# A transformer block on eight cores: transpositions moved from TensorE to the DMA queues, and projection rounds placed evenly

**Trace summary.** The page is one execution under the profiler, slowest core; times in us unless marked ns, Lnnn a source line. Parts: engine busy times, 40 slices in busy tenths (PEclk is TensorE's granted clock), DMA queues, the critical chain, the costliest instruction groups (busy, mean ns, idle before and its releaser), DMA issues.

```text
span 2897.9 us, 46768 instructions; the slowest of 8 cores (2881.7 to 2897.9 us)
## 1 busy us (share of the span) xinstructions
PE 2463.2 (85%) x15998; PEld 1182.2 (41%) x16130; DVE 1657.3 (57%) x2998; ACT 1132.2 (39%) x1315; POOL 605.5 (21%) x605
## 2 busy tenths in 40 slices
PE   4777777777676767776769999999999999999998
PEld 2333333343333333333324444444444444444444
DVE  4656565536656666653455556556556556566564
ACT  2366666764336656675322212212212222222221
POOL 3434443334334454431210000000000000000000
PEclk9998888659898888965889999999999999999999
DMA  4433333447214444454910000000000000000000
GB/s 123 110 108 121 123 104 105 141 144 220 85 70 139 129 141 125 129 184 149 292 63 15 30 15 30 30 15 30 27 18 30 22 23 30 17 28 30 15 23 22
DMA packets 83661, 235.82 MB, mean 81 GB/s; under 512 B 9192, under 2 KB 29672, under 8 KB 81896
## 3 DMA queue, kind: packets, MB, share of 16 engines
q1 hardware_dynamic: 73640, 197.17, 21.4%
q0 software_dynamic: 8064, 23.07, 2.8%
q10 hardware_dynamic: 1728, 12.58, 1.5%
HBM read 192.94 MB, written 46.14 MB: 83 GB/s over the span
## 4 chain that ended last, share of the span: by engine, by line
PE 66%; DVE 10%; issue 7%; ACT 7%; POOL 5%; DMA 3%; ACTq 1%; DVEq 1%; SPq 0%; POOLq 0%
PE pS L771 38%; PE pU L771 20%; ACT pball L365 6%; PE pT L771 5%; POOL statq L966 3%; PE pT L932 2%; DVE obt L514 2%; DMA s_x<-outst 1%; DVE zb L474 1%; DVE statq L467 1%; DVE bn L435 1%; POOL pball L1010 1%; DVE bn L436 1%; DVE msum L497 1%; DMA xin<-x_in 1%
## 5 line engine op out<-in xcount | busy, mean ns | idle before, releaser
L771 PE MATMUL pS<-w,xqT 128*128 128x512 fp8e4 x4096 | 917.5, 380 | 1.8 <-ACT xqT L410 1.4
L365 ACT ACTIVATE pball<-pS,cols 128x1024 bf16<-128x1024 f32 (+3 forms) x640 | 609.2, 986 | 199.2 <-PE pU L771 185.0
L401 ACT ACTIVATE slb<-pS,cols 128x512 f32<-128x512 f32 x256 | 175.9, 687 | 1049.7 <-PE pS L771 1049.7
L771 PEld LDWEIGHTS pS<-w,xqT 128*128 128x128 bf16 x4096 | 394.6, 98 | 451.2 <-issue 7.7
L616 DVE SCALAR_TENSOR_TENSOR tf<-pS,cols,slb 128x512 f32<-128x512 f32 x256 | 192.1, 750 | 496.8 <-ACT slb L401 485.3
L771 PE MATMUL pU<-w,tqT 128*128 128x512 fp8e4 x2048 | 447.2, 379 | 1.4 <-ACT tqT L406 1.4
L966 POOL TENSOR_TENSOR mv<-mv,nhalf 128x1 f32<-128x1 f32 x96 | 78.8, 821 | 1328.8 <-DVE mv L648 1096.4
L771 PE MATMUL pU<-vall,pball 128*128 128x65 bf16 x4352 | 284.1, 213 | 76.5 <-DVEq L518 38.8
L966 POOL TENSOR_TENSOR statq<-statq,nhalf 128x8 f32<-128x8 f32 x128 | 243.3, 1901 | 325.9 <-DVE statq L469 325.8
L771 PEld LDWEIGHTS pU<-w,tqT 128*128 128x128 bf16 x2048 | 200.3, 98 | 242.9 <-issue 1.5
L771 PEld LDWEIGHTS pU<-vall,pball 128*128 128x128 bf16 x4352 | 205.1, 109 | 224.4 <-issue 216.1
(11 more groups left out here) (111 smaller groups left out, 2289.5 us busy)
## 6 DMA issues: line engine op xcount, KB each, us to landing
wst<-wg SPq DMA_DIRECT2D x64, 512.0 KB, 5.1
wst<-wu SPq DMA_DIRECT2D x64, 512.0 KB, 4.4
wst<-wd SPq DMA_DIRECT2D x64, 512.0 KB, 4.6
xin<-x_in SPq DMA_DIRECT2D x32, 512.0 KB, 6.6
pw<-wqk SPq DMA_DIRECT2D x32, 512.0 KB, 4.4
xres<-x_in SPq DMA_DIRECT2D x32, 512.0 KB, 6.9
s_x<-outst POOLq DMA_DIRECT2D x32, 512.0 KB, 5.0
x1b<-s_x SPq DMA_DIRECT2D x32, 512.0 KB, 4.0
```

Source lines behind the costliest of these rows:

```text
L365: a.activation(heads(pbuf(N))[:, :, c0:512], heads(scb(N)[:])[:, :, c0:512], AF.Exp, bias=mbias, scale=1.0 / 64).then_inc(exp_a, 1)
L401: a.activation(slb[:, (n % 2) * 512:(n % 2 + 1) * 512], gub(n)[:, 0:512], AF.Silu, scale=sgate(t)).then_inc(si_a, 1)
L771: return t.matmul(out_ap, lhsT, rhs, start=start, stop=stop, tile_position=tp, skip_group_check=True)
```

**Starting point.**

| | us |
|---|---|
| time before, median of 3 runs (2900.86 to 2906.61) | 2905.3 |
| the profiled execution's own time | 2899.41 |
| its span on the slowest core (cores 2881.7 to 2897.9) | 2897.9 |
| TensorE busy | 2463.2 (85%) |
| VectorE busy | 1657.3 (57%) |
| ScalarE busy | 1132.2 (39%) |
| GpSimd busy | 605.5 (21%) |
| mean DMA rate | 81 GB/s |

**Task.**

```python
# x: (16, 2048, 1024) f32; 16 heads of 64; feed-forward width 4096
def attn(h):                               # h = layernorm(x)
    qk = (h @ W_qk / sqrt(1024)).reshape(b, l, 16, 128).transpose(0, 2, 1, 3)
    q, k = split(qk, 2, axis=-1)
    q, k = layernorm(q, q_scale, q_bias), layernorm(k, k_scale, k_bias)   # eps 1e-6
    v = heads(h @ W_v / 32)
    expA = exp(q @ k.T / 64) * tril(ones)
    return merge_heads(expA / expA.sum(-1) @ v) @ W_out / 32

def act_quant(x):                          # 8-bit steps for each token
    s = 127 / clip(max(abs(x), axis=-1), 1e-5)
    return clip(round(x * s), -128, 127) / s

def weight_quant(w):                       # -1, 0, 1 times one scale
    s = 1 / clip(mean(abs(w)), 1e-5)
    return clip(round(w * s), -1, 1) / s

def bitlinear(x, w): return act_quant(x) @ weight_quant(w).T
def ffn(h): return bitlinear(silu(bitlinear(h, w_gate)) * bitlinear(h, w_up), w_down)

x = x + layernorm(attn(layernorm(x)))
x = x + layernorm(ffn(layernorm(x)))
```

**Modification.** Every transposition leaves TensorE. SyncE issues DMAs with a transposing write instead, from SBUF to SBUF: the normed tile (`lntb` to `ln1a`), z (`zb` to `qkeven` or `qkodd`, where VectorE then applies scale and bias in place), O (four tiles at a time, into the space of `ln1a`, which now holds all 16 tiles of O), and the quantised tiles of the feed-forward stage (`xqb` to `xqT`, `tqb` in four parts to `tqT`). ScalarE's copies from PSUM go away with them. The order of the columns of W_qk changes on the host, so that z comes out of one transposition in the order wanted. The 48 projection rounds stand 16/3 slots apart instead of 5, each in four parts of two products instead of three parts, and their steps on ScalarE and VectorE come at other slots (VectorE's last step 13 slots behind the round instead of 9). The weight loads of the attention stage are issued three tiles earlier and their slots follow the new grid. The 12 loads of the quantised weights at the end of the second sequence are split into 4, 3 and 5; the last 5 go to the space of `ln1a` and are issued after the last output tile's copy.

```diff
-ROUNDS = [(d, r, (d - 1) * 2 * UP + 5 * r) for d in range(1, ND) for r in range(NT)]
+
+ROUNDS = [(1 + i // NT, i % NT, 16 * i // 3) for i in range((ND - 1) * NT)]
...
-    oT = lambda j: oTb[:, (j % 2) * 1024: (j % 2 + 1) * 1024]
+    oT = lambda j: ln1a[:, j * 1024: (j + 1) * 1024]
...
+    grid = [16 * i // 3 for i in range(60)]
+    extra = [i for i in range(48) if i % 2 == 0 or i % 12 == 11] + list(range(48, 58))
+    wtask = {b: k for k, b in enumerate(sorted([grid[i] + 5 for i in range(58)]
+                                               + [grid[i] + 8 for i in extra]))}
...
+        def turn_norm(k):
+
+            tt = k % NT
+            y.wait_ge(ln_v, k + 1)
+            dst = ln1a[:].rearrange("p (a x) -> p a x", x=2048)[:, :, tt * 128:(tt + 1) * 128]
+            y.dma_start(dst, lnt(tt), transpose=True).then_inc(d_lt[k % 2], 16)
+
+        def turn_z(R):
+
+            o = (R % NT) * 128
+            y.wait_ge(z_v, R + 1)
+            y.dma_start(qk(R // NT)[:].rearrange("p (j x) -> p j x", x=2048)[:, :, o:o + 128],
+                        zbuf(R), transpose=True).then_inc(d_z[R % 2], 16)
+
+        def turn_o(s, g):
+
+            y.wait_ge(ob_v, s * n_grp[NU] + n_grp[NU] - 3 + g)
+            for tt in range(4 * g, 4 * g + 4):
+                y.dma_start(oT(tt).rearrange("p (a x) -> p a x", x=128),
+                            obt[:, tt * 1024:(tt + 1) * 1024], transpose=True).then_inc(d_ot[g], 16)
+
+        def load_w(gi):
+
+            if gi % 96 == 0:
+                y.wait_ge(val_t, NT * (gi // 96 + 1))
+            if gi >= 4:
+                y.wait_ge(wused_v, gi - 3)
+            y.dma_start(wslot(gi), wtiles[gi % 96][1]).then_inc(d_w[gi % 4], 16)
...
+                y.wait_ge(op_t, NT)
+            turn_norm(s * NT)
+            turn_norm(s * NT + 1)
+            for tt in range(NT + 1):
+                if tt + 2 < NT:
+                    if tt + 4 < NT:
+                        load_x(s * NT + tt + 4)
+                    turn_norm(s * NT + tt + 2)
+                if tt:
+                    turn_z(rno(s, 0, tt - 1))
+                if tt + 2 in ptile:
+                    load_piece(s * 16 + ptile[tt + 2])
+            for i in range(3):
+                load_w(s * 96 + i)
             for V in range(NU + 1):
                 if V in wtask:
                     k = wtask[V]
-                    gi = s * 96 + k
-
-                    if k == 0:
-                        y.wait_ge(val_t, NT * (s + 1))
-                    if gi >= 4:
-                        y.wait_ge(wused_v, gi - 3)
-                    y.dma_start(wslot(gi), wtiles[k][1]).then_inc(d_w[gi % 4], 16)
+                    if k + 3 < 96:
+                        load_w(s * 96 + k + 3)
...
+                if V - 8 in round_at:
+                    turn_z(rno(s, *round_at[V - 8]))
...
+                if V and group_end[V - 1] and UNITS[V - 1][0] == NP - 1:
+                    g = UNITS[V - 1][1]
+                    if g == 0:
+
+                        y.wait_ge(pj_t, NT * ND * (s + 1))
+                    turn_o(s, g)
...
+        for T in range(-1, TT_ALL + 2):
+            if T >= 2:
+                k = T - 2
+                y.wait_ge(ep_v, k + 1)
+                y.dma_start(out_hbm[k * 128:(k + 1) * 128, :],
+                            outf[:, (k % 2) * 1024:(k % 2 + 1) * 1024]).then_inc(d_out[k % 2], 16)
+                if k + 4 < TT_ALL:
+                    y.dma_start(x1_(k), s_x1[(k + 4) * 128:(k + 5) * 128, :]).then_inc(d_x1[k % 4], 16)
+            if T + 1 < TT_ALL:
+
+                y.wait_ge(xq_v, T + 2)
+                if T >= 1:
+                    y.wait_ge(gu_t, 8 * T)
+                y.dma_start(xqT[:, (T + 1) % 2 * 1024:((T + 1) % 2 + 1) * 1024].rearrange(
+                    "p (c q) -> p c q", q=128), xqb[:], transpose=True).then_inc(d_xt, 16)
+            if 0 <= T < TT_ALL:
+                if T:
+                    y.wait_ge(dn_t, T)
+                for j in range(4):
+                    y.wait_ge(tq_v, 4 * T + j + 1)
+                    y.dma_start(tqT[:, j * 1024:(j + 1) * 1024].rearrange("p (c q) -> p c q", q=128),
+                                tqb[:, j * 1024:(j + 1) * 1024], transpose=True).then_inc(d_tt, 16)
...
+            for tt in range(NT):
+
                 k = s * NT + tt
-                if tt < NT:
-                    a.wait_ge(ot_t, k + 1)
-                    if tt >= 2:
-                        a.wait_ge(op_t, k - 1)
-                    a.copy(oT(tt), trb(tt)).then_inc(ot_a, 1)
-                if tt:
-
-                    k -= 1
-                    mv = mv2[:, (k % 2) * 8:(k % 2) * 8 + 8]
-                    a.wait_ge(nb_v, k + 1)
-                    if k >= 3:
-                        a.wait_ge(d_x1st[k % 3], 16 * (k // 3))
-                    a.activation(outst(k), scb(k)[:], AF.Identity, bias=mv[:, 4:5],
-                                 scale=mv[:, 3:4]).then_inc(on_a, 1)
-                if s == SEQ - 1 and tt == 1:
-
+                mv = mv2[:, (k % 2) * 8:(k % 2) * 8 + 8]
+                a.wait_ge(nb_v, k + 1)
+                if k >= 3:
+                    a.wait_ge(d_x1st[k % 3], 16 * (k // 3))
+                a.activation(outst(k), scb(k)[:], AF.Identity, bias=mv[:, 4:5],
+                             scale=mv[:, 3:4]).then_inc(on_a, 1)
+
+                if s == SEQ - 1 and tt == 0:
                     a.wait_ge(d_pst[0], 16 * 48)
                     a.wait_ge(d_pst[1], 16 * 48)
-                    for i in range(12):
-                        a.dma_start(w8[:, i * 8192:(i + 1) * 8192].bitcast(U8),
-                                    s_w8[:, i * 8192:(i + 1) * 8192]).then_inc(d_w8[i], 16)
-
-
-        n_tr = 0
-        for t in range(-1, TT_ALL + 1):
+                    for i in range(4):
+                        load_w8(i)
+                if s == SEQ - 1 and tt == 4:
+                    for i in range(9, 12):
+                        load_w8(i)
+        for i in range(4, 9):
+            load_w8(i)
...
-            both = qk(R // NT)[:].rearrange("p (c i t) -> p c i t", c=2, i=2)
-            v.wait_ge(zt_t, R + 1)
-            v.tensor_scalar(both[:, 0, :, o:o + 128], trb(R)[:, 0:256].rearrange("p (i t) -> p i t", i=2),
-                            sQ, bQ, ALU.mult, ALU.add)
-            v.tensor_scalar(both[:, 1, :, o:o + 128], trb(R)[:, 256:512].rearrange("p (i t) -> p i t", i=2),
-                            sK, bK, ALU.mult, ALU.add).then_inc(pj_v, 1)
+            both = qk(R // NT)[:].rearrange("p (c i t) -> p c i t", c=2, i=2)[:, :, :, o:o + 128]
+            v.wait_ge(d_z[R % 2], 16 * (R // 2 + 1))
+            v.tensor_scalar(both[:, 0], both[:, 0], sQ, bQ, ALU.mult, ALU.add)
+            v.tensor_scalar(both[:, 1], both[:, 1], sK, bK, ALU.mult, ALU.add).then_inc(pj_v, 1)
...
-                if V - 9 in round_at:
-                    qk_evac(rno(s, *round_at[V - 9]))
-                if V - 4 in round_at:
-                    z_stats(rno(s, *round_at[V - 4]))
-                if V in wtask and V % 5 == 4:
-                    (w_sum if s == 0 else w_round)(wtask[V])
+                if V - 13 in round_at:
+                    qk_evac(rno(s, *round_at[V - 13]))
+                if V - 5 in round_at:
+                    z_stats(rno(s, *round_at[V - 5]))
                 if V - 7 in round_at:
                     z_make(rno(s, *round_at[V - 7]))
                 if s == 1 and V - 1 in wtask:
                     w_clip(wtask[V - 1])
-                if V in wtask and V % 5 != 4:
+                if V in wtask:
...
-            for i, j in enumerate((0, 2, 1, 3)):
-                m = t.transpose(trb(R)[:, i * 128:(i + 1) * 128],
-                                zbuf(R)[:, j * 128:(j + 1) * 128], ident[:])
-            m.then_inc(zt_t, 1)
...
-                t.wait_ge(ln_a, s * NT + tt + 1)
+                t.wait_ge(d_lt[tt % 2], 16 * ((s * NT + tt) // 2 + 1))
...
-                for b, ics in ((V, range(0, 3)), (V - 1, range(3, 6)), (V - 2, range(6, 8))):
-                    if b in round_at:
-                        project(s, *round_at[b], ics)
-            t.wait_ge(ob_v, (s + 1) * n_grp[NU])
+                for part in range(4):
+                    if V - part in round_at:
+                        project(s, *round_at[V - part], range(2 * part, 2 * part + 2))
...
-            o_transpose(0)
             for tt in range(NT):
                 k = s * NT + tt
-                if tt + 1 < NT:
-                    o_transpose(tt + 1)
-                t.wait_ge(ot_a, k + 1)
-                if tt >= 2:
+                if tt % 4 == 0:
+                    t.wait_ge(d_ot[tt // 4], 64 * (s + 1))
+                if tt < 2:
+                    t.wait_ge(exp_a, NU * (s + 1))
...
-                if 1 <= T and n < 4:
-                    if n == 0:
-                        t.wait_ge(tq_v, 4 * T)
-                    if n_tr >= 2:
-                        t.wait_ge(tr_a, n_tr - 1)
-                    for j in range(8):
```

(133 more changed lines are left out.)

32 lines of the change are left out of this document (1 added, 31 removed).

**Effect.** Run time went down by 3.0%.

The changed kernel takes 2816.1 us (median of 4 runs, 2812.0 to 2825.9) against 2904.7 us before, a ratio of 0.9702 with a 95% interval of 0.9673 to 0.9730. In some executions the cores of one die run at a lower clock and take some per cent longer; those are left out of every ratio here. The profiled execution's span on its slowest core is 2817.1 us, against 2897.9.

What follows compares the result with a forecast made beforehand. The prediction took TensorE alone to bound the feed-forward stage, where the change gives most. It summed 72 + 16 + 20 - 15 = 93 us saved, so about 2812 us, range 2770 to 2960.

Steps and rivals of the forecast that it cites:

- The main cause: Feed-forward stage: TensorE alone sets the time, busy 1365 of 1377 us; the change removes five groups of transpositions a tile.
- The size of that term: Feed-forward stage: 2.25 us saved a tile of 43.67 us, 72 us over 32 tiles.
- window from 1521 us: Feed-forward stage as the forecast read it, 1521 us to the end: TensorE busy 1365 of 1377 us.
- The transposing DMAs stay hidden: Feed-forward stage: four 256 KB transfers fit under 27.6 us of gate/up pieces, 6.9 us each; DMA engines 7% busy.
- The rival of 9 us a transfer and 3080 us in all: Feed-forward: 256 KB takes about 9 us, tile 49.8 us, 196 us more, about 3080 us; chance of slower 0.25.
- The projection stages: Projection stages together with the waits for z: 20 us saved.
- The output projections: Output projection: VectorE and GpSimd's roots carry nearly as long a chain as TensorE; 0.5 us saved a tile, 16 us.
- 15 us given back: Losses from O's last DMAs, later loads for the feed-forward stage and more DMA beside weight streams: 15 us in all.
- the last group of O: Last group of O: nothing covers its transposing DMAs now; one part of a 15 us loss.
- The attention stages: Attention part: TensorE waits 64.5 us for z, 52.2 for O's copy, 19.0 for the normed tile; most will not come back.
- the spreading of the rounds: Projection rounds set further apart: counted as nothing.
- more DMA beside the weight streams: Added DMA traffic beside the weight streams: one part of a 15 us loss.

**Why the prediction was right in its sum, and where its terms were not.**

The forecast was 2812 us, by terms of 72, 16 and 20 us saved and 15 given back; 2816.1 us was measured.

- **The main cause.** TensorE alone set the time of the feed-forward stage, and each tile lost its five groups of eight transpositions. With only that stage's transpositions put back on TensorE, the changed kernel took a ratio of 0.9858 to before instead of 0.9702, and the stage 1422.9 us instead of 1366.9. These 56.0 us, less 13.4 us lost at its start, are about half of the gain. The projection stages and the output projections gave most of the rest.
- **The size of that term was off.** The forecast took 2.25 us for each of 32 tiles, 72 us. The tile went from 43.67 to 41.89 us, 1.78 less, and the stage from 1421.0 to 1366.9, 54.1 less. (The forecast's window from 1521 us leaves out the first tile; the stage starts at 1478 us, and TensorE was busy 1401 of its 1420 us.) The step that failed is that TensorE would still be the only limit. The chain of waits in a tile now leaves it for VectorE, whose steps for the next tile's input delay the product of a gate/up pair, and TensorE waited 13.2 us in 31 waits for it. The transpositions had stood between the pieces and given VectorE that time: with them back on TensorE the chain was TensorE's own again, and the tile 43.67 us.
- **The transposing DMAs stay hidden: right within the stage.** The forecast allowed 6.9 us for each 256 KB. From issue to landing the quantised products took 3.2 us in the median and 4.0 at most, and TensorE waited for one of this kind once, 7.8 us in the first tile, where it had waited 6.6 us before. The rival of 9 us a transfer and 3080 us in all is refuted. The Trainium skill (page "Advanced Engine Details and Errata", section "X-Bar Transpose (TRN2)") says that transposing DMAs are as fast as plain ones. In time to landing the trace agrees: 128 KB of z took 2.5 and 2.8 us in the median, and a plain store of 128 KB 2.4 us in the kernel before. In the work of the DMA engines it does not: they were busy 7% of the stage for 24 GB/s of plain traffic, and 16% more for the 30 GB/s that the transpositions added, nearly twice as much for each byte. The page "VectorE: DVE Perf Modes" of the Trainium skill (section "The three transpose paths") gives 1309 ns for a 128 x 128 block by DMA; eight such blocks one after another would be an estimated 10.5 us, and the measured 3.2 us for eight shows that a multiple of the block's time is not what a transfer takes.
- **The projection stages: right.** The forecast was 20 us, with the waits for z. The first projection stage lost 8.3 us, and the second, from the last output-projection product to the next exp, 10.6 (136.5 to 125.9, medians of the 8 cores), 18.9 in all. z is the cause: with z alone back on TensorE they took 167.8 and 135.1 us, 11.1 and 9.2 more than with the change.
- **The output projections: right in sum, for another reason.** The forecast was 0.5 us for each of 32 tiles, 16 us. From its first to its last product the first sequence's went from 79.2 to 81.4 us (medians of the 8 cores), and the second's from 99.6 to 81.9: 2.2 us more on the one and 17.7 less on the other. The second's had been 20 us longer than the first's mostly because ScalarE, which copied O for TensorE, also issued the 12 loads of the feed-forward weights there. On the slowest core of the kernel before, the issues took 15.1 us, ScalarE's copy stood 14.2 us behind them and TensorE as long for the copy:

```profile
PE pS L771 <- ACT oTb L377: 34.6, 12, 15.5
...
ACT oTb L377 <- issue: 14.2, 1, 14.2
```

On all 8 cores this longest wait was 11.4 to 15.5 us. The changed kernel has no such copy and issues the loads in three lots, the first two in 2.1 and 1.6 us; no run parts the two. This is luck: the forecast's reason was a shorter chain in every tile. In the first sequence a new wait appeared, of 12.6 us on the slowest core and 3.7 to 8.7 on the others. On the slowest core VectorE stood 11.6 us on the landing of a 1.5 KB transfer of weight sums, issued right behind two of O's transpositions; it took 11.8 us there, 4.9 to 8.2 on the other cores, and 2.0 before.
- **15 us given back: right in size, only in part for the reasons named.** 13.4 us were measured between the second sequence's first output-projection product and the first gate/up product. The forecast named the last group of O, but TensorE shows no wait for it on the slowest core. The trace shows the chain there: 9.7 us for the landing of the last output tile, which SyncE awaits ahead of the input's transposition, and then 13.3 us for that transposition, where 3.1 us is the median of its kind. It was issued while the last of five loads of 1 MB were still on their way, and behind three loads of 512 KB on its own queue; which of them held it up no run shows.
- **The attention stages: missed.** The forecast gave the spreading of the rounds nothing, and of losses there it named only more DMA beside the weight streams, within the 15 us. The first sequence's stage fell by 37.0 us and the second's rose by 32.1, and only because the two nearly cancel did the sum come out. The loss is one order on SyncE: the store of a quantised weight tile was put behind a load that waits for VectorE's rounding of a later tile, so VectorE's clip waited for the store, 138.0 us in 67 waits. With the store issued ahead of the load the stage fell from 523.9 to 476.9 us, and the kernel to 0.9555 of before. z's place on the same queue adds to it: with z back on TensorE the same wait was 82.5 us and the stage 496.8. So the move of z gained 11.1, 9.2 and 7.5 us in three stages and lost 27.1 in this one: as the loads and stores are ordered here, it was worth next to nothing in all.
- **The gain in the first sequence's attention** comes from several parts that do not add. Undone alone, the even spacing is worth 10.6 us and the move of z 7.5; undone together they are worth 29.6. The slots that hold rounds got shorter, not the stretch behind them. Of the 37.0 us, 7.4 are left without a cause that a run shows, and a kernel with both parts undone and the rounds cut in three as before was still 20.5 us shorter in that stage than the kernel before (457.4 against 477.9), so how the rest divides between the cut, the slots of the steps and the loads stays open.

**What to carry to other kernels.**

Where one engine alone fills a stage, work moved off it is worth less than its own time as soon as it had also been the slack of the next engine: look in the tile's chain for the engine that stands second, and at which piece. DMAs on a queue go in program order, so a wait put into the queue for one transfer holds all that follow; a store that frees a small buffer belongs ahead of any load that waits for later work. An engine that copies for another should not issue a long row of DMAs in between: here 12 of them held a copy, and TensorE with it, for 11 to 15 us. When a sum comes out right, compare stage by stage: here two terms of over 30 us that nobody had named cancelled, and a term of 16 us came out right for another reason than the one given.

**What the runs showed of the hardware.**

Behind the last projection round the granted clock falls to half. TensorE's busy share is not lower there but higher, since the same products last longer. A window with rounds and one behind them, of the kernel before (core 4, first sequence; start:end and length, busy us of each engine, granted clock, DMA share, GB/s):

```profile
core 4: us, PE busy (x) PEld busy (x) DVE busy (x) ACT busy (x) POOL busy (x), PEclk, DMA share, GB/s
...
482.00:522.00 40.00, 29.77 (x261) 13.45 (x266) 23.03 (x42) 25.70 (x29) 13.25 (x13) 0.83 0.29 88
...
602.00:642.00 40.00, 31.07 (x279) 16.65 (x278) 13.65 (x19) 28.41 (x29) 8.05 (x13) 0.50 0.26 86
```

The same of the changed kernel:

```profile
474.00:514.00 40.00, 30.14 (x299) 12.40 (x298) 27.21 (x48) 29.67 (x35) 19.82 (x19) 0.91 0.60 188
...
554.00:594.00 40.00, 33.65 (x306) 17.82 (x304) 14.06 (x17) 32.38 (x33) 7.59 (x12) 0.50 0.78 185
```

At 0.50 (1.2 GHz) TensorE is busy 33.65 of 40 us, at 0.91 it was 30.14. A score product of 512 columns from `qkodd` lasted 444 ns in the mean of the first window of the changed kernel and 599 ns in the second. A slot takes 1.2 to 1.3 us at half clock, with ScalarE busy 32.38 of 40 us, and 1.3 to 1.5 where rounds run at the higher clock; what the half clock alone costs these slots is not shown, as no run has them at the full one. A transposing DMA of 256 KB took SyncE 1.24 to 1.34 us to issue in the median of its kind, against 0.33 for a plain load of 512 KB, and in the feed-forward stage the DMA engines' busy share rose from 0.07 to 0.23 for 1.25 MB a tile.
